# Pairs one place ahead of TensorE, biases as a product, and a ring of six in the attention phase of a graph-network kernel

## Chip, core and metric

The kernel runs on one core of a Trainium2 chip. The metric is the device time of one launch in microseconds (us). All data are float32. TensorE is called PE below, VectorE DVE, ScalarE ACT, GpSimd POOL and SyncE SP, as in the profile.

## What is computed

2500 tokens of 512 channels go through a relational graph network, a linear-attention mixer and a mixture of eight experts. Cut to what matters here:

```python
xn = layernorm(x)
# graph part: one product per relation and direction, then a sum over 20000 edges
H_all = einsum('rod,nd->rno', W_rel, xn) + b_rel[:, None, :]        # 16 products 2500x512x512
agg = segment_sum(H_all[rel, tails], heads) + segment_sum(H_all[rel + R, heads], tails)
g = relu(xn @ W_self.T + b_self + agg)
# mixer: linear attention with 8 heads
z = layernorm(xn) * gamma + beta
q, k, v = split(z @ qkv_w.T + qkv_b)
q, k = elu(q) + 1, elu(k) + 1
kv, k_sum = k^T v per head, sum(k)
out = (q kv) / (q k_sum + 1e-8) @ out_w.T + out_b + xn
x = x + g + out
# then x + experts(layernorm(x)), which the change leaves alone
```

## The kernel before, in words

Tokens are padded to 20 tiles of 128. Every float32 product is made of three products of float32r halves: the operand is split into a high part (ACT copies it to float32r) and a low part (DVE subtracts), and `three` issues high x high, high x low and low x high, for each of four blocks of 128 channels: 12 matmuls of 512 columns.

**Relation phase** (to 1277 us). For 16 relations and the self product PE multiplies 20 tiles each; DVE adds the bias and SP stores the rows in `hh_d` (heads) or `ht_d` (tails). Edges were sorted by destination tile into 372 **pairs** of 128 gathered rows. For pair `st` POOL gathers two sets of rows into `G` (two indirect DMAs); ACT writes their high parts to `spp[st % 2]` (`hi_pair`); DVE writes two one-hot matrices `ohr[st % 2]` and the low parts `Gr` (`st_pre`); PE multiplies them with four matmuls into one bank (`pair`); DVE adds that bank to the accumulator tile (`st_add`). `spp`, `ohr` and the banks are doubled, so all of `hi_pair(st)`, `st_pre(st)` and `st_add(st - 2)` wait until PE has done pair `st - 2`. `G` and `Gr` hold four pairs: the gather of `st` waits for pair `st - 4`. The first 186 pairs lie in the second half of the relation phase, between its products.

**Attention phase** (1277 to 2014 us), 44 steps `it` of 8 places `s`. Each engine runs the same steps and places in its own queue, and each queue is in the order of the code. `stage(it)` says which token tile is at which stage (A to Y), and the stages are the letters in the code. Steps 2 to 21 make K and V of tiles 0 to 19 (stage B) and add to `kv` (C); steps 22 to 41 make Q (stage Q), then its transpose (U), `q kv` and its normalisation (O), and the output product (V, Y). A and L prepare the normalised input of the next tile for both halves. What PE does in a Q step: place 1 the Q product, place 2 the transposes of the next input (A), place 3 the transposes of the last Q (U), place 4 the output product, place 7 the transposes of `on` and the product with `kv`. In a K step: place 0 the `kv` products, 1 the K product, 2 the input transposes, 3 the V product, and in 16 steps two small products with `betw` (places 2 and 6).

The other 186 pairs are spread over steps 2 to 43, four or five a step, behind the work of places 1, 3, 5 and 7, and where there are five of place 0 too; `pair_of_step` says which. **@n** below is the pair of place n, and a step with @0 is a five-pair step. At its place each of ACT, DVE and PE does its share of the pair, after its other work of that place.

The K and Q biases are added by DVE from a broadcast row (`brd`, L1218 and L1223), after which ACT takes `exp` and `relu` (`kE`, `kR`), and DVE makes `kt` of them. The output bias is added by DVE too (L1175).

Of the kernel before, what the change touches and what calls it, by code (L numbers as in the profile page):

```python
# [5 lines left out]
F32 = mybir.dt.float32  # L6
# [21 lines left out]
NP = 2 * SH  # L28
NX = 8
# [24 lines left out]

def pairs_of_tile(q, i):

    if q <= QS:
        return range(0)
    n, first, last = NT * (q - QS - 1) + i, 3, NT * R
    at = [SH * max(0, t - first) // (last - first) for t in (n, n + 1)]  # L60
    return range(*at)
# [10 lines left out]
def pair_of_step(it, s):  # L72

    first, steps = 2, 44
    if it < first or s % 2 == 0 and s:
        return None
    a, b = (SH * (t - first) // (steps - first) for t in (it, it + 1))
    n = b - a
    at = (1, 3, 5, 7, 0)[:n]
    order = sorted(at)  # L80
    return SH + a + order.index(s) if s in order else None
# [7 lines left out]

STEPS = 44  # L90


def build(nc, x, src, dst, et, w_all, b_all, gam_col, bet_col, insT, gate, rmod, gamw, betw, out,
          hh_d, ht_d, xn_d, tab_d):
    with ExitStack() as ctx:
# [29 lines left out]
        msg = sb("msg", [P, 4 * D], I32)  # L125
        HS = sb("HS", [P, HB, D])
# [44 lines left out]
        kR, kb = xb[:, 34, :], xb[:, 35, :]  # L171
# [50 lines left out]
        def even(st):  # L222
            return G[:, 2 * (st % 4), :]

        def odd(st):
            return G[:, 2 * (st % 4) + 1, :]

        def both(T, st):
            return T[:, 2 * (st % 4):2 * (st % 4) + 2, :]
# [3 lines left out]
        def pair_bank(st):  # L233
            return psb[6 + st % 2 if st < SH else st % 2]
# [19 lines left out]
        def zmix(i):  # L254
            return xb[:, 12 + i, :] if i < 16 else (Wraw[:, 0, :], Wraw[:, 1, :], UM[:, 8, :], UM[:, 9, :])[i - 16]
# [41 lines left out]
        def _(sp):  # L297
# [24 lines left out]
            for q in range(NQ):  # L322
                for i in range(NT):
                    if i == 0:
# [3 lines left out]
                        load_b(sp, ORDER[q + 1], (q + 1) % 2)  # L328
# [31 lines left out]
            def step(it, A=None, L=None, B=None, C=None, Q=None, U=None, O=None, V=None, Y=None):  # L360
# [3 lines left out]
                if it == 0:  # L364
# [6 lines left out]
                    for h in range(HB):  # L371
                        sp.wait_ge(S(f"h_out{h}"), 16 * NREL * NT // HB)
                    sp.dma_start(bb[0:NX, :], b_all[WX:WX + NX, :]).then_inc(S("eb_in"), 16)
                    load_bw(0)
                if it % 2 == 0 and 2 <= it <= 14:
                    load_bw(it // 2)
# [4 lines left out]
                if it == 22:  # L381
# [44 lines left out]
        def _(pool):  # L426
# [60 lines left out]
            for st in range(NP):  # L487
# [5 lines left out]
                wait(pool, "st_pe", st - 3)  # L493
                for t, landed, to in ((2 * st, f"g_even{st % 4}", even(st)), (2 * st + 1, f"g_odd{st % 4}", odd(st))):
                    pool.indirect_dma_start(  # L495
                        out=to, out_offset=None, in_=hh_d if st < SH else ht_d,
# [24 lines left out]
        def _(act):  # L521
# [8 lines left out]
            def hi_pair(st):  # L530
                if st == 0:
                    act.wait_ge(S("tb_ok"), 1)
                act.wait_ge(S(f"g_even{st % 4}"), 16 * (st // 4 + 1))
                wait(act, "st_pe", st - 1)
                act.wait_ge(S(f"g_odd{st % 4}"), 16 * (st // 4 + 1))
                act.activation(spp[:, st % 2], both(G, st), ACT.Copy).then_inc(S("st_hi"), 1)  # L536
# [47 lines left out]
            def step(it, A=None, L=None, B=None, C=None, Q=None, U=None, O=None, V=None, Y=None):  # L584
# [10 lines left out]
                for s in range(8):  # L595
                    if s == 1 and A is not None:
# [3 lines left out]
                    if s == 5 and V is not None:  # L600
                        y_res(V)
                    if s == 6 and B is not None:
                        act.wait_ge(S("m_k2"), B + 1)
                        act.activation(kE, kb, ACT.Exp, bias=vbias[:, B:B + 1])
                        act.activation(kR, kb, ACT.Relu, bias=vbias[:, B:B + 1]).then_inc(S("m_e"), 1)
# [846 lines left out]
```

## Time and profile before

| what | us |
|---|---|
| median of 3 runs (2347.67 to 2354.79) | 2353.99 |
| time of the profiled execution | 2343.53 |
| its span | 2341.8 |
| PE, DVE, ACT, POOL busy | 2084.8, 1812.3, 733.5, 1328.0 |
| relation phase, second half, 160 tiles | 650 to 1277 |
| attention phase | 1277 to 2014 |

A row with a start shows one instruction or a run of like ones: start, duration, engine, line, operation, output and input; the brackets give the idle time of that engine before it and what ended it. A matmul's duration is longer than what it occupies PE, since they are pipelined, and so are those of ACT and DVE by about a tenth of a us: what an instruction occupies is read from the start of it to that of the next one.

### The profile page before, as it was taken

To read this page: it belongs to the slowest core of one execution; us is meant where nothing else is said; L and a number is where in the kernel's file an instruction comes from. 1 tells how busy PE (TensorE), PEld (TensorE's weight loads), DVE (VectorE), ACT (ScalarE), POOL (GpSimd) and SP (SyncE) were. 2 spreads that over 40 slices of the span, in tenths; PEclk is the share of its full clock that TensorE was granted. 3 is DMA by queue.
4 is the path that set the end of the run, shared out by engine and by line. 5 is a ranking of instruction groups with operands and counts; after the bars stand their busy time and mean duration, and the time that the engine had idled before them with its cause. 6 is when DMAs were issued, how large, how long until landed. Compare 5 with 4: busy or idle time off the path is not lost. (4 is left out here: it accounts for less than half of the span.)

```text
span 2341.8 us, 29861 instructions
## 1 busy us (share of the span) xinstructions
PE 2084.8 (89%) x9564; PEld 1620.7 (69%) x9564; DVE 1812.3 (77%) x3623; ACT 733.5 (31%) x1022; POOL 1328.0 (57%) x1198
## 2 busy tenths in 40 slices
PE   5999899999999999999998888887688888558995
PEld 4878777777787887878876566666566766456871
DVE  5698988998888888888887576676688888784446
ACT  4100000000023333333332454555466655441110
POOL 1007777777367777777775465576566656103225
PEclk9999999999999999999999799998799999778995
DMA  5533322222067878877878565555565556434547
GB/s 202 177 113 114 113 91 78 90 88 73 21 208 246 247 235 247 248 243 238 249 243 208 179 208 168 172 171 149 157 185 172 179 179 157 140 126 140 165 142 243
DMA packets 175698, 398.54 MB, mean 170 GB/s; under 512 B 35368, under 2 KB 35752, under 8 KB 175544
## 3 DMA queue, kind: packets, MB, share of 16 engines
q0 software_dynamic: 77216, 218.64, 33.4%
q1 hardware_dynamic: 98328, 177.99, 21.6%
q8 instruction: 79, 1.29, 0.2%
q14 instruction: 75, 0.61, 0.1%
HBM read 283.99 MB, written 112.53 MB: 169 GB/s over the span
## 5 line engine op out<-in xcount | busy, mean ns | idle before, releaser
L685 PE MATMUL ps<-Wh,xTh 128*128 128x512 f32 x1600 | 649.1, 406 | 21.5 <-DVE Wl L289 9.8
L687 PE MATMUL ps<-Wh,xTl 128*128 128x512 f32 x1600 | 631.3, 395 | 0.0
L686 PE MATMUL ps<-Wl,xTh 128*128 128x512 f32 x1600 | 631.3, 395 | 0.0
L495 POOL DMA_INDIRECT G<-h_tails,tbl x372 | 431.9, 1161 | 298.4 <-PE ps L716 204.8
L536 ACT ACTIVATE spp<-G 128x1024 fp32r<-128x1024 f32 x372 | 391.9, 1057 | 656.4 <-PE ps L716 305.5
L495 POOL DMA_INDIRECT G<-h_heads,tbl x372 | 458.5, 1233 | 194.6 <-issue 122.2
L1075 DVE TENSOR_TENSOR Gr<-G,spp 128x1024 fp32r<-128x1024 f32 x372 | 454.4, 1222 | 141.0 <-ACT spp L536 140.6
L475 POOL DMA_INDIRECT table_scratch<-msg x333 | 332.3, 998 | 220.6 <-DVE msg L1005 119.3
L715 PE MATMUL ps<-spp,ohr 128*128 128x512 f32 x744 | 313.0, 421 | 123.1 <-DVE acc L1081 121.4
L685 PEld LDWEIGHTS ps<-Wh,xTh 128*128 128x128 f32 x1600 | 305.2, 191 | 93.0 <-DVE Wl L289 10.7
L687 PEld LDWEIGHTS ps<-Wh,xTl 128*128 128x128 f32 x1600 | 304.3, 190 | 67.3
L686 PEld LDWEIGHTS ps<-Wl,xTh 128*128 128x128 f32 x1600 | 305.1, 191 | 62.5
L1066 DVE TENSOR_TENSOR HS<-ps,brd 128x512 f32<-128x512 f32 x320 | 220.5, 689 | 136.0 <-PE ps L687 126.7
L716 PE MATMUL ps<-Gr,ohr 128*128 128x512 f32 x744 | 301.3, 405 | 0.0
L715 PEld LDWEIGHTS ps<-spp,ohr 128*128 128x128 f32 x744 | 142.9, 192 | 193.4 <-DVE Gr L1075 150.5
L1081 DVE TENSOR_TENSOR acc<-ps,acc 128x512 f32 x372 | 254.7, 685 | 9.5 <-DVE acc L1081 5.8
L285 ACT ACTIVATE Wh<-Wraw 128x512 fp32r<-128x512 f32 x80 | 49.5, 623 | 560.7 <-DMA Wraw<-in_w_all 453.3
L1072 DVE TENSOR_TENSOR ohr<-iotaf,tbl 128x256 fp32r<-128x256 f32 x372 | 157.7, 424 | 24.6 <-PE ps L716 24.3
L716 PEld LDWEIGHTS ps<-Gr,ohr 128*128 128x128 f32 x744 | 144.3, 194 | 25.7
L508 POOL DMA_INDIRECT HS<-xn_scratch,fts x47 | 45.3, 963 | 152.6 <-PE ps L891 98.7
L707 PE MATMUL ps<-G 128*128 128x372 f16 x666 | 120.8, 322 | 0.0
L1019 DVE TENSOR_SCALAR G<-G 128x128 f16<-128x128 f16 x333 | 110.5, 332 | 0.0
(263 smaller groups left out, 2423.4 us busy)
## 6 DMA issues: line engine op xcount, KB each, us to landing
h_heads<-HS SPq DMA_DIRECT2D x160, 256.0 KB, 2.0
h_tails<-HS SPq DMA_DIRECT2D x160, 256.0 KB, 3.7
Wraw<-in_w_all SPq DMA_DIRECT2D x84, 256.0 KB, 3.8
xb<-xn_scratch SPq DMA_DIRECT2D x60, 256.0 KB, 3.6
h_heads<-Wraw SPq DMA_DIRECT2D x47, 256.0 KB, 2.0
xb<-in_betw SPq DMA_DIRECT2D x8, 1024.0 KB, 7.2
G<-h_heads,tbl POOLq DMA_INDIRECT x372, 4.6
G<-h_tails,tbl POOLq DMA_INDIRECT x372, 3.9
```

The source lines that it names most:

```text
L475: pool.indirect_dma_start(out=tab_d, out_offset=bass.IndirectOffsetOnAxis(ap=adr[:, c:c + 1], axis=0), in_=pay[:, c, :], in_offset=None).t ...
L495: pool.indirect_dma_start(out=to, out_offset=None, in_=hh_d if st < SH else ht_d, in_offset=bass.IndirectOffsetOnAxis(ap=tbl[:, t, 0:1], a ...
L536: act.activation(spp[:, st % 2], both(G, st), ACT.Copy).then_inc(S("st_hi"), 1)
L685: a = pe.matmul(ps, lh(k), rh(k), start=k == 0, stop=False)
L686: a = pe.matmul(ps, lh(k), rl(k), start=False, stop=False)
L687: a = pe.matmul(ps, ll(k), rh(k), start=False, stop=k == KC - 1)
L715: pe.matmul(ps, ohr[:, st % 2, j, :], spp[:, st % 2, j, :], start=j == 0, stop=False)
L716: a = pe.matmul(ps, ohr[:, st % 2, j, :], Gr[:, 2 * (st % 4) + j, :], start=False, stop=j == 1)
L1066: dve.tensor_tensor(to, psb[i % HB][:], brd[:, q % 2, :], ALU.add).then_inc(S("h_ev"), 1)
L1072: dve.tensor_tensor(ohr[:, st % 2], iotaf[:].unsqueeze(1).to_broadcast([P, 2, P]), loc[:, 2 * st:2 * st + 2, 1].unsqueeze(2).to_broadcast( ...
L1075: dve.tensor_tensor(both(Gr, st), both(G, st), spp[:, st % 2].bitcast(F32), ALU.subtract).then_inc(S("st_lo"), 1)
L1081: dve.tensor_tensor(acc[:, bass.ds(col, D)], pair_bank(st)[:], acc[:, bass.ds(col, D)], ALU.add).then_inc(S("st_ad"), 1)
```

## The change

Four things, all in the attention phase or at its border:

- **Order.** ACT and DVE do their share of a pair one place earlier than PE (`pair_after`), and before their other work of that place. DVE does `st_add(st - 2)` before `st_pre(st)` instead of after it.
- **Number.** Ten pairs fewer lie in the relation phase (176 = `SA`), and 196 in steps 0 to 41 of the attention phase (before 186 in steps 2 to 43).
- **Biases.** The K, Q and output biases come from a matmul with two rows (a high and a low part of the bias, times ones) that opens each accumulation. Three rows are prepared in steps 1 to 3 with four DVE instructions each (`bias_row`). DVE's three bias additions go, ACT reads K and Q from the bank, and two broadcast loads on SP with their waits go.
- **Ring.** From pair 176 on six pairs of gathered rows instead of four. The `betw` loads and products come two steps later.

```diff
+SA = SH - 10
+GA, GB = 4, 6
+PSTEPS = 42
 def pair_of_step(it, s):
-    first, steps = 2, 44
...
+    a, b = ((NP - SA) * t // PSTEPS for t in (it, it + 1))
+    places = sorted((1, 3, 5, 7, 0, 4)[:b - a])
+    return SA + a + places.index(s) if s in places else None
+
+def pair_after(it, s):
+    return pair_of_step(it + (s + 1) // 8, (s + 1) % 8)
...
 # POOL
-                wait(pool, "st_pe", st - 3)
+                g, _, left = ring(st)
+                if left is not None:
+                    pool.wait_ge(S("st_pe"), left + 1)
+                elif st >= SA:
+                    pool.wait_ge(S("h_pe"), NT * NQ)
...
 # ACT, step
                 for s in range(8):
+                    st = pair_after(it, s)
+                    if st is not None:
+                        hi_pair(st)
...
-                    if s == 5 and V is not None:
+                    if s == 6 and V is not None:
                         y_res(V)
...
-                    if s == 6 and Q is not None:
-                        act.wait_ge(S("m_k2"), NT + Q + 1)
-                        act.activation(kE, kb, ACT.Exp)
-                        act.activation(kR, kb, ACT.Relu).then_inc(S("m_e"), 1)
+                    if s == 5 and Q is not None:
+                        act.wait_ge(S("m_k"), NT + Q + 1)
+                        act.wait_ge(S("m_k3"), NT + Q)
+                        act.activation(kE, psb[2][:], ACT.Exp)
+                        act.activation(kR, psb[2][:], ACT.Relu).then_inc(S("m_e"), 1)
...
-                    st = pair_of_step(it, s)
-                    if st is not None:
-                        hi_pair(st)
 # PE
+            def proj(ps, s, q, name, bias=None):
+                if bias is not None:
+                    pe.matmul(ps, onr, HSr[0:2, bias, :], start=True, stop=False)
...
 # DVE
+            def bias_row(j):
+                dve.wait_ge(S("b_rows"), 48)
+                b = HS[0:2, j, :]
+                ch(dve.tensor_copy(bh, b))
+                ch(dve.tensor_tensor(bl, b, bh.bitcast(F32), ALU.subtract))
+                ch(dve.tensor_scalar(bl, bl, ident[0:2, 1:2], None, ALU.mult))
+                dve.scalar_tensor_tensor(HSr[0:2, j, :], bh.bitcast(F32), ident[0:2, 0:1], bl, ALU.mult, ALU.add).then_inc(S("b_row"), 1)
...
             def y(O):
                 dve.wait_ge(S("y_r"), O + 1)
-                ch(dve.tensor_tensor(yb, yb, brd[:, 0, :], ALU.add))
                 dve.wait_ge(S("o_p"), O + 1)
...
                 for s in range(8):
+                    st = pair_after(it, s)
+                    if st is not None:
+                        if st >= SA + 2:
+                            st_add(st - 2)
+                        st_pre(st)
...
-                        dve.tensor_tensor(kb, psb[2][:], brd[:, 1, :], ALU.add).then_inc(S("m_k2"), 1)
+                    if s == 6 and 1 <= it < 4:
+                        bias_row(it - 1)
 # SP, step 22 and 23
-                    sp.wait_ge(S("m_k2"), NT)
-                    load_b(sp, WQ, 1)
...
-                    sp.wait_ge(S("kvs_ok"), 1)
-                    load_b(sp, WO, 0)
```

How the order moves, at the two places that matter. ACT's queue before, from the `exp` and `relu` of a Q step into the five-pair step after it (L536 is `hi_pair`, L566 and L573 the next input, L615 the transposed Q in `qT`, L559 the input of stage A, L582 the output's high part):

```order
L608 ACTIVATE xb<-xb 128x512 [waits m_k2]
L609 ACTIVATE xb<-xb 128x512
L566 ACTIVATE xb<-ps,bcol,gcol 128x128 [waits m_lo,m_tr]
L566 ACTIVATE xb<-ps,bcol,gcol 128x128 x3
L573 ACTIVATE xTh<-xb 128x512 [waits m_k,act_ch]
L615 ACTIVATE xb<-ps 128x512 [waits o_pe,q_tr]
L536 ACTIVATE spp<-G 128x1024 [waits g_odd3,st_pe,g_even3]
L536 ACTIVATE spp<-G 128x1024 [waits g_odd0,st_pe,g_even0]
L559 ACTIVATE xb<-xb,nb,rs 128x512 [waits m_tr,z_in]
```

ACT's queue now at the same place (L558 is `hi_pair`, L599 the residual, L588 and L595 the next input, L642 `qT`):

```order
L635 ACTIVATE xb<-ps 128x512 [waits m_k3,m_k]
L636 ACTIVATE xb<-ps 128x512
L558 ACTIVATE spp<-xb 128x1024 [waits g1_5,st_pe,g0_5]
L599 ACTIVATE xb<-xb,mv,sd 128x512 [waits y_in]
L558 ACTIVATE spp<-G 128x1024 [waits g1_0,st_pe,g0_0]
L588 ACTIVATE xb<-ps,bcol,gcol 128x128 [waits m_lo,m_tr]
L588 ACTIVATE xb<-ps,bcol,gcol 128x128 x3
L595 ACTIVATE xTh<-xb 128x512 [waits m_k,act_ch]
L642 ACTIVATE xb<-ps 128x512 [waits o_pe,q_tr]
```

Both pair copies, of @7 and of the next step's @0, stood behind `qT`, and now stand ahead of the next input and of `qT`.

DVE's queue before, from `kt` (L1232) to the first pair of the next step; L1201 is the low part of the next Q product's input, L1175 and L1177 the output:

```order
L1232 SCALAR_TENSOR_TENSOR xb<-xb 128x512 [waits q_tr,m_e]
L1072 TENSOR_TENSOR ohr<-iotaf,tbl 128x256 [waits st_pe]
L1075 TENSOR_TENSOR Gr<-G,spp 128x1024 [waits st_hi]
L1078 TENSOR_LOAD stoff
L1078 ISA x2
L1081 ISA [waits st_ad,st_pe]
L1081 TENSOR_TENSOR acc<-ps,acc 128x512
L1201 TENSOR_TENSOR xTl<-xb,xTh 128x512 [waits m_hi]
L1175 TENSOR_TENSOR xb<-xb,brd 128x512 [waits y_r]
L1177 TENSOR_TENSOR xb<-ps,xb 128x512 [waits o_p,dve_ch]
```

DVE's queue now, from `kt` (L1268) on; L1245 is the low part of the Q product's input, L1216 the output:

```order
L1268 SCALAR_TENSOR_TENSOR xb<-xb 128x512 [waits q_tr,m_e]
L1108 TENSOR_LOAD stoff
L1108 ISA x2
L1111 ISA [waits st_ad,st_pe]
L1111 TENSOR_TENSOR acc<-ps,acc 128x512
L1102 TENSOR_TENSOR ohr<-iotaf,tbl 128x256 [waits st_pe]
L1105 TENSOR_TENSOR Gr<-G,spp 128x1024 [waits st_hi]
L1245 TENSOR_TENSOR xTl<-xb,xTh 128x512 [waits m_hi]
L1216 TENSOR_TENSOR xb<-ps,xb 128x512 [waits o_p,y_r]
```

The share of @1 (an addition, a one-hot, a low part) now stands ahead of the low part that the Q product of place 1 waits for; before, @7's share stood there, and @1's came behind it.

## Rows read from the trace of the kernel before

**Rows 1.** Stretches: from:to, length, PE, PEld, DVE, ACT, POOL busy, clock, DMA, GB/s.

```profile
900.00:1260.00 360.00, 356.85 (x1542) 287.80 (x1541) 302.20 (x438) 123.94 (x126) 270.54 (x219) 1.00 0.80 241
...
1300.00:1640.00 340.00, 293.92 (x1275) 216.32 (x1275) 229.47 (x327) 180.64 (x274) 206.91 (x174) 0.93 0.56 171
1680.00:1990.00 310.00, 260.53 (x1318) 212.23 (x1319) 268.13 (x426) 186.19 (x283) 194.40 (x174) 0.96 0.60 174
```

**Rows 2.** Waits, 1275 to 1640 us: us in total, times, longest.

```profile
ACT spp L536 <- DMA G<-h_tails,tbl: 65.7, 21, 7.6
```

**Rows 3.** Waits, 1640 to 2012 us.

```profile
PE ps L715 <- DVE acc L1081: 67.9, 41, 10.7
```

**Rows 4.** K and Q bias additions: duration ns min/median/max, first and last start.

```profile
L1218 DVE TENSOR_TENSOR xb<-ps,brd x20: 680/682/692, 1304.3 to 1630.7; 128x512 f32<-128x512 f32 x20
...
L1223 DVE TENSOR_TENSOR xb<-ps,brd x20: 675/682/692, 1663.1 to 1965.7; 128x512 f32<-128x512 f32 x20
```

**Rows 5.** Timeline of PE, one Q step (start, duration, what).

```profile
1840.90 0.60 PE L746 MATMUL ps<-ident,xb 128*128 128x128 f32 x4
1841.34 0.39 PE L817 MATMUL ps<-xb 128*128 128x128 f32 x2
...
1843.34 0.47 PE L715 MATMUL ps<-spp,ohr 128*128 128x512 f32 x1 [0.16 <-DVE acc L1081]
...
1847.34 0.47 PE L715 MATMUL ps<-spp,ohr 128*128 128x512 f32 x1 [2.82 <-DVE acc L1081]
...
1848.35 0.39 PE L685 MATMUL ps<-xTh 128*128 128x512 f32 x1
...
1851.09 0.40 PE L715 MATMUL ps<-spp,ohr 128*128 128x512 f32 x1
...
1852.03 0.60 PE L786 MATMUL ps<-ident,xb 128*128 128x128 f32 x4
```

**Rows 6.** Timeline of ACT, the same Q step.

```profile
1852.28 1.06 ACT L536 ACTIVATE spp<-G 128x1024 fp32r<-128x1024 f32 x1 [1.92 <-PE ps L716]
1853.60 0.63 ACT L608 ACTIVATE xb<-xb 128x512 f32<-128x512 f32 x1 [0.26 <-DVE xb L1223]
...
1854.65 1.49 ACT L566 ACTIVATE xb<-ps,bcol,gcol 128x128 f32<-128x128 f32 x4
...
1856.72 0.58 ACT L615 ACTIVATE xb<-ps 128x512 f32<-128x512 f32 x1
```

**Rows 7.** Timeline of DVE, the same Q step.

```profile
1850.81 0.42 DVE L1072 TENSOR_TENSOR ohr<-iotaf,tbl 128x256 fp32r<-128x256 f32 x1
1851.14 1.22 DVE L1075 TENSOR_TENSOR Gr<-G,spp 128x1024 fp32r<-128x1024 f32 x1
1852.28 0.68 DVE L1081 TENSOR_TENSOR acc<-ps,acc 128x512 f32 x1
1852.88 0.68 DVE L1223 TENSOR_TENSOR xb<-ps,brd 128x512 f32<-128x512 f32 x1
```

**Rows 8.** Timeline of PE, a `betw` product in a K step.

```profile
1481.14 1.02 PE L760 MATMUL ps<-xb 128*8 128x512 f32 x2
```

**Rows 9.** Timeline of all engines at the start of the attention phase.

```profile
1276.72 0.69 DVE L1081 TENSOR_TENSOR acc<-ps,acc 128x512 f32 x1 [0.68 <-PE ps L716]
...
1286.95 0.63 ACT L285 ACTIVATE Wh<-Wraw 128x512 fp32r<-128x512 f32 x1 [0.45 <-DMA Wraw<-in_w_all]
...
1299.72 0.77 PE L685 MATMUL ps<-Wh,xTh 128*128 128x512 f32 x1 [1.34 <-DVE xTl L1201]
```

**Rows 10.** DVE on 8 partitions and 512 columns, by line.

```profile
L1245 DVE SCALAR_TENSOR_TENSOR HS<-HS,g,ps x1: 726/726/726, 1570.4 to 1570.4; 8x512 f32<-8x512 f32 x1
```

**Rows 11.** Timeline, between the K steps and the Q steps.

```profile
1648.37 0.81 ACT L559 ACTIVATE xb<-xb,nb,rs 128x512 f32<-128x512 f32 x1 [8.94 <-DMA xb<-xn_scratch]
...
1663.14 0.69 DVE L1223 TENSOR_TENSOR xb<-ps,brd 128x512 f32<-128x512 f32 x1 [6.52 <-DMA brd<-in_b_all]
```

**Rows 12.** Last outputs of the attention phase, by line.

```profile
L1177 DVE TENSOR_TENSOR UM<-ps,xb x2: 691/692/692, 2007.2 to 2013.2; 128x512 f32<-128x512 f32 x2
```

More of the change, by code:

```diff
@@ L28 @@
 NP = 2 * SH
+SA = SH - 10
+GA, GB = 4, 6
+STEPS = 44
+PSTEPS = 42
 NX = 8
@@ L52, in stored, with ring @@
     return NT * q + i - (NT if q > QS else 0)
+def ring(st):
+    if st < SA:
+        return st % GA, st // GA, st - GA if st >= GA else None
+    n, g = st - SA, (st - SA) % GB
+    before = len(range(g, SA, GA)) if g < GA else 0
+    return g, before + n // GB, st - GB if n >= GB else SA - 1 - (SA - 1 - g) % GA if g < GA else None
 def pairs_of_tile(q, i):
@@ L59, in pairs_of_tile @@
     n, first, last = NT * (q - QS - 1) + i, 3, NT * R
-    at = [SH * max(0, t - first) // (last - first) for t in (n, n + 1)]
+    at = [SA * max(0, t - first) // (last - first) for t in (n, n + 1)]
     return range(*at)
@@ L72, in pair_of_step @@
 def pair_of_step(it, s):
-    first, steps = 2, 44
-    if it < first or s % 2 == 0 and s:
-        return None
[L77 to L81, printed above, removed]
+    if not 0 <= it < PSTEPS:
+        return None
+    a, b = ((NP - SA) * t // PSTEPS for t in (it, it + 1))
[3 more added lines that the diff above has]
+    return pair_of_step(it + (s + 1) // 8, (s + 1) % 8)
 def stage(it):
@@ L220, in build, with raw, low @@
         adr = msg[:, 2 * EC:3 * EC]
[L222 to L229, printed above, removed]
+        def raw(st):
+            g = 2 * ring(st)[0]
+            return G[:, g:g + 2, :] if g < 2 * GA else xb[:, 16 + g:18 + g, :]
+        def low(st):
+            g = 2 * ring(st)[0]
+            return Gr[:, g:g + 2, :] if g < 2 * GA else xTl[:, (g - 4) * D:(g - 2) * D].rearrange("p (a d) -> p a d", a=2)
         loc = tbl[:, :, :].bitcast(F32)
         def pair_bank(st):
-            return psb[6 + st % 2 if st < SH else st % 2]
+            return psb[6 + st % 2 if st < SA else st % 2]
         def xt(T, k, i):
@@ L682, in _, with three @@
         def _(pe):
-            def three(ps, lh, ll, rh, rl):
+            def three(ps, lh, ll, rh, rl, first=True):
                 for k in range(KC):
-                    a = pe.matmul(ps, lh(k), rh(k), start=k == 0, stop=False)
+                    a = pe.matmul(ps, lh(k), rh(k), start=first and k == 0, stop=False)
                     a = pe.matmul(ps, lh(k), rl(k), start=False, stop=False)
@@ L715, in pair @@
                     pe.matmul(ps, ohr[:, st % 2, j, :], spp[:, st % 2, j, :], start=j == 0, stop=False)
-                    a = pe.matmul(ps, ohr[:, st % 2, j, :], Gr[:, 2 * (st % 4) + j, :], start=False, stop=j == 1)
+                    a = pe.matmul(ps, ohr[:, st % 2, j, :], low(st)[:, j, :], start=False, stop=j == 1)
                 a.then_inc(S("st_pe"), 1)
```

94 lines of the change are left out of this document (48 added, 46 removed).

## The prediction

> **What bounds the kernel now.** I read the stretches first. In the relation phase PE is busy for 99% of the time at full clock, so there each matmul counts. In the attention phase no engine is full: in its K half PE has 86%, DVE 67%, ACT 53%; in its Q half PE has 84%, DVE 86%, ACT 60%, at a mean clock of 0.93 and 0.96 [rows 1]. So waits set the time there. In the list of waits, ACT waits 65.7 us for gathered rows in the K half [rows 2], and PE waits 67.9 us ahead of pairs for DVE in the Q half [rows 3]. The steps' length comes from the two bias additions: 19 intervals from 1304.3 to 1630.7 are 17.18 us each (K), and 19 from 1663.1 to 1965.7 are 15.93 us each (Q) [rows 4]. Whatever the change does to a step counts 19 times in each half.
>
> **What a step is made of.** All prices are start to start. PE [rows 5]: a product of 12 matmuls 1848.35 to 1851.09 = 2.74 us, so 0.23 a matmul; a pair 1851.09 to 1852.03 = 0.94; four transposes 0.44; transposes of `on` and product with `kv` 1840.90 to 1843.18 = 2.28. ACT [rows 6]: `hi_pair` 1.06; `exp` and `relu` 1853.60 to 1854.65 = 1.05; next input and `qT` 1854.65 to 1857.30 = 2.65. DVE [rows 7]: one-hot 0.33, low part 1.14, an operation of 512 columns 0.60, so a pair with its addition 2.07. Handing over costs about 0.1.
>
> *Trial on the kernel before.* Laying these out in queue order, with each pair's waits on the pair two before, I get 15.1 us for a Q step of four pairs and 17.2 for one of five. With 4.43 pairs a step (186 over 42) that is 16.0; the rows say 15.93. The stall is the one in the trace: PE waits 2.82 us ahead of a pair for low part and addition [rows 5]. So the method holds for Q steps. For K steps it gives 14.9 against 17.18; the missing 2.3 us are gathers that land late (65.7 us over 20 steps) and the lower clock, which it leaves out.
>
> **The Q half.** The change takes the pairs' stall away: low part and addition are now done a place ahead. What is late next? There are 4.67 pairs a step (196 over 42), so two steps in three have five. In them ACT makes the high part of the next step's @0 *before* the next input and `qT`, and that copy must wait until PE has done @5. PE does nothing between @5 and the work that needs `qT`. Time 0 is the end of @5:
>
> - ACT: copy for @0 0.1 to 1.15, input and `qT` to 3.8. PE starts `on` and `kv` at 3.9 (**stall 3.9**), ends 6.2; @7 to 7.1; @0 to 8.05.
> - The Q product needs its input's low part, which stands in DVE's queue behind the share of @1, which waits for @7. DVE: addition to 7.8, one-hot 8.1; ACT's copy 7.2 to 8.25; low part to 9.5; the input's low part ready at 10.2 (**stall 2.15**).
> - PE: Q product with bias row 2.97 to 13.2; @1 14.1; two sets of transposes 15.0; @3 15.9; output product 18.9; @5 at 19.8.
>
> A five-pair step is thus 19.8 us. In a four-pair step ACT starts the input during the output product, `qT` is 0.8 late, the second stall is gone, and the step is 13.7. Steps 23 to 41 hold 13 fives and 6 fours: 13 x 19.8 + 6 x 13.7 = 340 against 303: **+37 us**. Bounds: +28 (a five at 19.1) to +45 (at 20.4).
>
> *Clock.* The Q half ran at 0.96 [rows 1]: 8% of its 310 us at 1.2 GHz instead of 2.4, some 12 us lost, 0.65 a step, with a stall of 2.8 in the step shown. The stalls become 3.9 and 2.15, close together. I take as much again for each of the 13 steps, **+9**, between 0 and +22 (1.7 a step, half of what the `kv` product and @7 behind the stall would take longer at half clock). The Trainium skill, "TensorE: Matmul & The Clock Gate", section "What's actually happening", says that the clock's default is throttled and that activity releases it; if that bit after each of the 13 stalls, this term would be at its +22 and the sum 13 higher. The row speaks for less: after the 2.82 us gap the next product still ran at 0.23 a matmul [rows 5].
>
> **The K half.** Here DVE loses the bias addition and gets 0.24 pair more. The same copy for @0 stands ahead of the input and of V's copy `vt`, which the next `kv` product needs. From the end of @5: a `betw` product 1.0 [rows 8], @7 ready at 1.5, `vt` at 2.8 (four pairs) or 3.8 (five), `kt` at 4.1 (five), then `kv` 1.8, K product 2.97, `betw`, transposes, V product 2.74, @3, @5. That gives 15.7 and 16.9, a mean of 16.5. The ring of six takes the late gathers away: a slot is asked for again two pairs later, some 7 us. I add 0.4 for the clock: 16.9 against 17.18, 19 times: **-5 us**. Bounds: -17 (16.3) to +12 (17.8, if a third of the unexplained 2.3 stays and the clock falls).
>
> **The border.** Ten pairs leave the relation phase, where PE is full: 10 x 0.94 = **-9.4**. They come back at the start. There the last addition is at 1276.7, V's weights are split at 1287.6, and the first K product starts at 1299.7, 23 us after the first [rows 9]; PE is mostly idle. Now 10 pairs stand ahead of that K product, in ACT's and DVE's queues too. The first can run 13.4 us after the border; each next one costs DVE 2.07 and in twos a chain of 4.3 (copy, low part, matmuls at half clock): nine more end near 33; one `bias_row` and the input's low part bring the K product to 39: **+16** (10 to 20). The cover of idle PE is real but too short.
>
> *Bias rows.* Four chained DVE instructions on 512 columns; the nearest row has 0.73 on 8 partitions [rows 10], so 3 us each. The first is in the sum above. The other two stand ahead of `kt`, which `kv` waits for: +2.1 and +3.0, **+5** (2 to 6). The 60 bias matmuls are inside the steps above.
>
> *Between the halves.* DVE waited 6.52 us for the Q bias's broadcast, and that goes; the late input of 8.94 us stays, since its load still waits behind the output weights [rows 11]. With the pair's copy ahead of that input I get **-8** (-12 to -4).
>
> *The end.* The last Q bias addition is at 1965.7, the last output at 2013.9: 48.2 us [rows 4, 12] for rest of a step, two steps with nine pairs, and a tail. Steps 42 and 43 have no pairs now. What is left: rest of step 41 9.4, then three output products and two transpose groups, chained through normalisation and split, to 26, and 2 for the clock: **-20** (-24 to -16).
>
> **Sum**: +37 + 9 - 5 - 9.4 + 16 + 5 - 8 - 20 = +24.6 us on the profiled execution's 2343.5: 2368, or 1.0105. Its time is 0.45% under the median of the runs, 2354; with the same ratio the median is 2378. All bounds one way give -21 or +76 us; with independent terms I expect 2345 to 2408 in this case.
>
> **Rivals.**
>
> *The pairs' stall goes and nothing follows it (faster).* PE would be its own bound. A K step needs 4.67 x 0.94 + 2.97 + 2.74 + 0.44 + 1.8 + 2.0 = 14.3, a Q step 4.39 + 5.94 + 1.32 + 1.84 = 13.5. Then the halves give -55 and -46, and with the rest -117: 2237. A half of it, 2290, is likelier. For it: PE's only steady wait is ahead of pairs [rows 3], and two engines lose work. Against: the copy for @0 must come after @5 by its double buffer, and PE's queue has nothing else there. It decides at qT's wait: it must be under 1 us in five-pair steps. Chance 0.15.
>
> *The K half gains as much as the Q half loses (no change).* If late gathers were nearly all of the excess and the clock rose to 1, a K step of 15.6 would give -30 instead of -5: -0.4 us in all, 2354. Chance 0.15.
>
> *The clock falls with the stalls (slower still).* Two stalls in each of 13 Q steps and one in each K step: Q +22, K at 17.9 (+14): about +57, 2411. Against: the clock held 0.96 on the mean with stalls like the 2.8 us one [rows 1, 5]. Chance 0.12.
>
> My forecast has 0.58. Of that, 0.04 lie below -0.3% and 0.01 within 0.3%, where most terms go the good way. About 0.3% is what a measurement of this kernel can tell from no change. Faster by more: 0.15 + 0.04 = 0.19; within: 0.16; slower: 0.65. The range of 2335 to 2412 leaves out most of the first rival and the top of the third.
>
> **What would show it.** In the changed kernel: Q steps that alternate between some 13.7 and 19.8 us by their number of pairs; PE waiting some 3.9 us for ACT's `qT` ahead of the transposes of `on`, and 2 us for DVE's input low part ahead of the Q product; almost no wait of PE ahead of pairs; ACT's wait for gathers in the K half mostly gone; K steps near 16.9; the first K product 39 us after the relation phase; no 6.5 us wait for a broadcast; 28 us from the last `exp` of Q to the last output. If five-pair Q steps are under 17 us, the step "what is late next" is wrong.

## The result, and the profile of the changed kernel

The changed kernel takes 2475.07 us (2468.49 to 2476.50), the kernel before 2354.15 in the same comparison: a ratio of 1.0515 (1.0488 to 1.0541 at 95%), slower by 121 us. The profiled execution has a span of 2473.8 us, and a mean granted clock of 0.90.

Stretches of the changed kernel, columns as in [rows 1]: from:to, length, PE, PEld, DVE, ACT, POOL busy, clock, DMA, GB/s. The first lies in the relation phase, the second in the K half and the third in the Q half.

```profile
640.00:1250.00 610.00, 608.65 (x2650) 492.65 (x2649) 500.76 (x756) 201.38 (x206) 440.17 (x351) 1.00 0.76 234
1310.00:1650.00 340.00, 303.40 (x1148) 207.51 (x1148) 201.08 (x284) 156.11 (x236) 204.03 (x162) 0.85 0.53 164
1700.00:2100.00 400.00, 327.80 (x1311) 251.85 (x1310) 257.90 (x404) 190.73 (x296) 229.54 (x180) 0.80 0.48 142
```

The relation phase is as it was. In the halves PE is busy for 89% and 82% of the time, about as before (86 and 84), but at a clock of 0.85 and 0.80 in place of 0.93 and 0.96: the busy share alone hides what happened.

The bias additions of [rows 4] are gone; the first `exp` of a step marks it instead. By line (duration ns min/median/max, first and last start), K above and Q below:

```profile
L630 ACT ACTIVATE xb<-ps,vbias x20: 666/672/674, 1317.3 to 1694.2; 128x512 f32<-128x512 f32 x20
```

```profile
L635 ACT ACTIVATE xb<-ps x20: 577/580/582, 1716.4 to 2116.8; 128x512 f32<-128x512 f32 x20
```

That is 19.84 us a K step (17.18 before) and 21.07 a Q step (15.93 to 15.98 before). The places where the profiled span's 132 us came from, each from first to last event:

| part | before to after, us | difference | forecast |
|---|---|---|---|
| end of the relation phase | 1276.7 to 1261.8 | -15 | -9 |
| from there to the first K product | 23.0 to 47.2 | +24 | +16 |
| first K product to first `exp` | | +2 | 0 |
| 19 K intervals | 17.18 to 19.84 each | +50 | 0 (-5, bias rows +5) |
| last K `exp` to first Q `exp` | 31.2 to 22.2 | -9 | -8 |
| 19 Q intervals | 15.98 to 21.07 each | +97 | +46 |
| last Q `exp` to last output | 46.3 to 28.6 | -18 | -20 |

So the borders came out near the forecast, and both halves far above it.

Waits of the changed kernel (us in total, times, longest), first in the K half, 1310 to 1700 us:

```profile
PE ps L794 <- DVE xb L1263: 22.0, 13, 4.0
...
PE ps L739 <- DVE Gr L1105: 10.3, 13, 1.5
...
PE ps L739 <- DVE xTl L1105: 5.0, 7, 1.5
...
PE ps L765 <- DVE xTl L1245: 4.5, 5, 1.3
```

and in the Q half, 1760 to 2160 us:

```profile
DVE acc L1111 <- PE ps L740: 134.9, 48, 7.1
...
PE ps L773 <- ACT xb L642: 42.4, 16, 3.7
...
PE ps L765 <- DVE xTl L1245: 18.7, 12, 2.1
```

L773 is the transpose of `on`, L739 the first matmul of a pair, L1111 the addition of a pair, L642 `qT`, L765 the bias matmul that opens a product, L1245 the input's low part, L794 the `kv` product and L1263 `kt`. Of ACT's 65.7 us for gathered rows [rows 2] 4.5 us are left in the K half, and PE's 67.9 us ahead of pairs [rows 3] are gone from the Q half. In the Q half DVE now waits for PE, where PE waited for DVE.

One five-pair Q step on PE (start, duration, what):

```profile
1902.93 0.49 PE L765 MATMUL ps<-HSr,xTl 2*128 2x512 f32 x1
1903.35 0.50 PE L709 MATMUL ps<-Wh,xTh 128*128 128x512 f32 x1
1903.69 0.39 PE L710 MATMUL ps<-Wl,xTh 128*128 128x512 f32 x1
...
1906.91 0.39 PE L740 MATMUL ps<-Gr,ohr 128*128 128x512 f32 x1
1911.04 1.11 PE L773 MATMUL ps<-ident,xb 128*128 128x128 f32 x4 [3.74 <-ACT xb L642]
1911.95 0.63 PE L847 MATMUL ps<-xb 128*128 128x128 f32 x2
...
1915.22 0.77 PE L739 MATMUL ps<-spp,ohr 128*128 128x512 f32 x1
1915.79 0.63 PE L740 MATMUL ps<-xTl,ohr 128*128 128x512 f32 x1
...
1918.35 0.63 PE L740 MATMUL ps<-xTl,ohr 128*128 128x512 f32 x1
1920.33 0.49 PE L765 MATMUL ps<-HSr,xTl 2*128 2x512 f32 x1 [1.35 <-DVE xTl L1245]
```

and ACT ahead of the stall:

```profile
1907.39 1.06 ACT L558 ACTIVATE spp<-xb 128x1024 fp32r<-128x1024 f32 x1 [2.43 <-issue]
1908.35 1.49 ACT L588 ACTIVATE xb<-ps,bcol,gcol 128x128 f32<-128x128 f32 x4
...
1910.41 0.58 ACT L642 ACTIVATE xb<-ps 128x512 f32<-128x512 f32 x1
```

Both forecast stalls stand there, and in their places. ACT is idle until PE has done @5 (its last matmul starts at 1906.91 and lasts 0.39; the profile names no releaser and writes "issue"), then makes the copy for the next @0, the next input and `qT`, and PE waits 3.74 us for that (forecast 3.9); then 1.35 us for the input's low part (forecast 2.15). What the forecast lacks is between them. The matmuls of @7 and @0 start 0.43 us apart, not 0.23, so PE is at 1.2 GHz: from 1911.04 to 1918.78 (the last start and 0.43) it takes 7.74 us for what the working had as 2.28 + 0.94 + 0.94 = 4.16. These 3.6 us less the 1 us that the stalls fell short make, with the other small differences, a step of 23.5 us out of the 19.8. By the starts of L635, the steps around it are:

```profile
1812.72 0.58 ACT L635 ACTIVATE xb<-ps 128x512 f32<-128x512 f32 x1
...
1839.32 0.58 ACT L635 ACTIVATE xb<-ps 128x512 f32<-128x512 f32 x1
...
1864.45 0.58 ACT L635 ACTIVATE xb<-ps 128x512 f32<-128x512 f32 x1
...
1878.50 0.58 ACT L635 ACTIVATE xb<-ps 128x512 f32<-128x512 f32 x1
...
1902.24 0.58 ACT L635 ACTIVATE xb<-ps 128x512 f32<-128x512 f32 x1
...
1925.76 0.58 ACT L635 ACTIVATE xb<-ps 128x512 f32<-128x512 f32 x1
```

26.6, 25.1, 14.0, 23.7, 23.5: fives and fours as forecast, the fours at 14.0 (13.7), the fives 4 to 7 us over 19.8.

All of the half clock can be counted in the trace. Of the 776 matmuls of products and pairs in the 19 Q intervals, 197 last 0.55 us or more (the others 0.39 to 0.51) and so occupy PE some 0.20 us longer than at full clock: 39 us. The work on `on` and `kv` takes 4.18 us in ten steps and 2.8 in two, against 2.20 in the others: 21 us more. That is about 60 us in the Q half. In the K half 189 such matmuls of 808 make 38 us. In the kernel before, 69 of 756 and 58 of 796 made 14 and 12 us.

The start of the attention phase (all engines), for [rows 9]:

```profile
1261.79 0.69 DVE L1111 TENSOR_TENSOR acc<-ps,acc 128x512 f32 x1 [0.25 <-PE ps L740]
...
1279.78 0.63 ACT L303 ACTIVATE Wh<-Wraw 128x512 fp32r<-128x512 f32 x1 [2.55 <-DMA Wraw<-in_w_all]
...
1282.66 0.79 PE L739 MATMUL ps<-spp,ohr 128*128 128x512 f32 x1 [15.36 <-DVE Gr L1105]
```

The first pair runs 21 us after the border, not 13.4. It stands on ACT behind the split of V's weights, and the last part of them came 18.0 us after the border, before 10.2 [rows 9]. That is the 8 us by which this term missed.

### The profile page after: what moved, and what is told of

Its sections match the earlier page's. It is cut to its first block and busy times, and to the rows that moved or that the text cites. A ratio compares the mean times of both kernels' runs of the same rounds, so it can differ in the third digit from the quotient of the medians.

```text
span 2473.8 us, 29970 instructions
## 1 busy us (share of the span) xinstructions
PE 2207.7 (89%) x9624; PEld 1692.3 (68%) x9624; DVE 1789.4 (72%) x3576; ACT 729.9 (30%) x1022; POOL 1377.4 (56%) x1198
## 3 DMA queue, kind: packets, MB, share of 16 engines
q0 software_dynamic: 77216, 218.64, 31.2%
## 5 line engine op out<-in xcount | busy, mean ns | idle before, releaser
L709 PE MATMUL ps<-Wh,xTh 128*128 128x512 f32 x1600 | 664.2, 415 | 16.0 <-DVE Wl L307 9.6
L710 PE MATMUL ps<-Wl,xTh 128*128 128x512 f32 x1600 | 641.8, 401 | 0.0
L711 PE MATMUL ps<-Wh,xTl 128*128 128x512 f32 x1600 | 641.6, 401 | 0.0
L558 ACT ACTIVATE spp<-G 128x1024 fp32r<-128x1024 f32 x308 | 325.5, 1059 | 686.6 <-PE ps L740 283.3
L1111 DVE TENSOR_TENSOR acc<-ps,acc 128x512 f32 x372 | 255.0, 685 | 307.1 <-PE ps L740 300.3
L516 POOL DMA_INDIRECT G<-h_tails,tbl x248 | 316.7, 1277 | 224.4 <-PE ps L740 165.7
L1105 DVE TENSOR_TENSOR Gr<-G,spp 128x1024 fp32r<-128x1024 f32 x308 | 375.9, 1220 | 20.6 <-ACT spp L558 19.1
L739 PE MATMUL ps<-spp,ohr 128*128 128x512 f32 x744 | 326.9, 439 | 46.5 <-DVE Gr L1105 34.9
L740 PE MATMUL ps<-Gr,ohr 128*128 128x512 f32 x616 | 255.5, 415 | 0.0
L739 PEld LDWEIGHTS ps<-spp,ohr 128*128 128x128 f32 x744 | 153.1, 206 | 107.3 <-DVE Gr L1105 53.6
L516 POOL DMA_INDIRECT xb<-h_tails,tbl x124 | 157.4, 1269 | 104.4 <-PE ps L740 74.3
L740 PEld LDWEIGHTS ps<-Gr,ohr 128*128 128x128 f32 x616 | 124.9, 203 | 24.3
```

Of the source, the lines that this page charges most:

```text
L516: pool.indirect_dma_start(out=raw(st)[:, j, :], out_offset=None, in_=hh_d if st < SH else ht_d, in_offset=bass.IndirectOffsetOnAxis(ap=tbl ...
L558: act.activation(spp[:, st % 2], raw(st), ACT.Copy).then_inc(S("st_hi"), 1)
L709: a = pe.matmul(ps, lh(k), rh(k), start=first and k == 0, stop=False)
L710: a = pe.matmul(ps, lh(k), rl(k), start=False, stop=False)
L711: a = pe.matmul(ps, ll(k), rh(k), start=False, stop=k == KC - 1)
L739: pe.matmul(ps, ohr[:, st % 2, j, :], spp[:, st % 2, j, :], start=j == 0, stop=False)
```

## The experiments

Theory A is the prediction's mechanism with a larger clock term: a pair's share ahead of its place stands before `qT` and the input's low part in strict queues, PE stalls, and after a stall it runs at 1.2 GHz. The rivals: B, the bias matmuls cost the time; R, the ring or the number of pairs do; D, the stalls alone cost it, whatever the clock. In the recorded expectations A is called Theory C, and B is Theory B.

**The order as before, all else as changed (e3).**

```diff
 # ACT
-                    st = pair_after(it, s)
-                    if st is not None:
-                        hi_pair(st)
...
-                    if s == 6 and V is not None:
+                    if s == 5 and V is not None:
                         y_res(V)
...
+                    st = pair_of_step(it, s)
+                    if st is not None:
+                        hi_pair(st)
```

The `exp` and `relu` go from place 5 back to 6, and DVE's share of a pair goes back likewise, with `st_add` behind `st_pre`.

> The changed kernel with the order of before: ACT and DVE do their share of a pair at PE's place, behind the other work, addition last. Biases, ring and 196 pairs over 42 steps stay. Theory C: qT and vt no longer wait for @5; the stall ahead of pairs comes back; Q step near 16.0 (before 15.93, less two DVE additions, plus 0.24 pair and the bias matmuls), K step near 17; total 2330 to 2360. Theory B: biases stay, so the clock stays near 0.80: over 2420.

2325.9 us, 0.989 (0.985 to 0.993) of before, so 149 us better than the changed kernel. K steps 16.7, Q steps 16.05; PE's long wait for `qT` is gone, and its wait ahead of pairs is back (59.5 us from 1310 to 1980 us). The order is the loss, and the other parts are a gain of 1.1%, a little more than expected.

**The same with the biases on DVE again (e7), and the order alone in the kernel before (e8).**

```diff
 # e8: the kernel before, its ring of four and its numbers of pairs
+                    st = pair_after(it, s)
+                    if st is not None:
+                        hi_pair(st)
...
-                    if s == 5 and V is not None:
+                    if s == 6 and V is not None:
                         y_res(V)
...
```

> The order and the biases both as before; what is left of the change is the ring of six, the ten pairs moved and steps 42 and 43 without pairs. Against the run with the order alone put back (2326) it prices the bias products where the order does no harm. They take 60 additions of 0.6 us off DVE and cost PE some 0.5 us each: expected within 15 us of 2326 (2320 to 2340). If the bias products are what made that run faster than the kernel before: 2350 or more; if they are dear also there: 2300.

> The kernel before, with only the order of the change (ACT and DVE a place ahead, addition first); ring of four, 186 pairs in steps 2 to 43, DVE biases. Steps with @0 are 18 of 42 instead of 28. If the order is the whole loss: the same wait for qT of 3 to 4 us in those steps, five-pair Q steps of 22 to 24 us at a clock under 0.88, total 2400 to 2440. If it takes the other parts to do harm: 2354 or less.

e7: 2329.8 us, 0.991 (0.988 to 0.994), 4 us from e3, within what the comparison can tell. The halves differ more: without the bias products a K step is 0.6 us shorter (16.1) and a Q step 1.1 us longer (17.1), and the two nearly cancel. e8: 2455.4 us, 1.043 (1.038 to 1.049), above what was expected. The waits of e8 in both halves (1310 to 2100 us) show the same stalls at that kernel's lines:

```profile
PE ps L751 <- ACT xb L623: 55.6, 18, 5.7
PE ps L772 <- ACT xb L627: 36.2, 20, 2.3
```

L623 is its `qT`, L627 its `vt`. So R falls as the cause of the loss, and B with it: with neither ring nor new numbers nor bias matmuls the order costs 105 us.

**The biases on DVE again, the order as changed (e4).**

```diff
-                        proj(psb[2][:], 0, QK, "m_k", bias=0)
+                        proj(psb[2][:], 0, QK, "m_k")
...
+                        dve.tensor_tensor(kb, psb[2][:], brd[:, 1, :], ALU.add).then_inc(S("m_k2"), 1)
```

> The changed kernel with the biases added by DVE as before (three additions and the two broadcast loads back, no bias matmuls, no bias rows). Theory C: the stalls of five-pair steps stay, and so does the low clock; 60 matmuls less on PE (0.5 us each in the trace) against 60 additions more on DVE: 2440 to 2475. Theory B: the clock returns to 0.93 or more and the total falls under 2400.

2459.8 us, 1.045 (1.042 to 1.048), inside its range. Q steps are 21.8, no shorter than with the products, K steps 17.75, 2.1 shorter. B falls for the Q half; in the K half the bias product has a share, in that order. About half of the 2.1 us is clock: 89 matmuls of the K half run at half clock, where 189 did.

**Idle matmuls in the stall (e1, e13).** Sixteen matmuls ahead of PE's wait for `qT`, in the steps that a five-pair step follows. They write the bank that the product with `kv` clears next, so nothing computed changes: ACT's and DVE's queues stay as they are, and PE is kept busy.

```diff
                     if s == 7 and O is not None:
+                        pe.wait_ge(S("o_n"), O + 1)
+                        if A is not None and len([r for r in range(8) if pair_of_step(it + 1, r) is not None]) == 5:
+                            for _ in range(16):
+                                pe.matmul(psb[5][:], mxh(1)[:, 0:P], mxh(1), start=True, stop=True, skip_group_check=True)
                         if U is not None:
                             pe.wait_ge(S("q_t"), U + 1)
```

> The changed kernel, with 16 idle matmuls of 512 columns in PE's queue ahead of its wait for qT, in the 12 Q steps that a five-pair step follows. They write a bank that the next product clears, so nothing computed changes. Theory C (the size I missed is half clock behind the two stalls of five-pair steps): 16 x 0.23 = 3.7 us fill the stall of 3.7 us, PE stays at 2.4 GHz, five-pair Q steps fall from some 25 us to some 20, the Q half's clock from 0.80 to over 0.90, total 2475 - 50 to -60 = 2420. Theory B (the two-row bias matmuls hold the clock down, or are dear by themselves): the steps keep their length and the clock stays near 0.80; total 2470 to 2480. A third outcome, that PE work itself is the bound: 12 x 3.7 us more, 2520.

2432.5 us, 1.0335 (1.0306 to 1.0365): 43 us better than the changed kernel, with 192 more matmuls; 50 to 60 were expected. PE in such a step:

```profile
1887.50 3.82 PE L838 MATMUL ps<-xTh 128*128 128x512 f32 x16
1891.41 0.66 PE L773 MATMUL ps<-ident,xb 128*128 128x128 f32 x4
1891.90 0.39 PE L851 MATMUL ps<-xb 128*128 128x128 f32 x2
```

and its stretch in the Q half:

```profile
1730.00:2060.00 330.00, 300.78 (x1419) 233.40 (x1417) 234.49 (x363) 174.62 (x271) 208.91 (x163) 0.95 0.52 153
```

The idle work fills 3.8 us, and the transposes behind it take 0.49 us where they took 0.91. The clock is 0.95 in place of 0.80, most five-pair steps 20.7 us, the fours 14.0 as before. This is what tells A from D: `qT` still comes 3.7 us after @5, and the time behind it is gone, though the second stall even grew (25.5 us in 12 times, from 1740 to 2100 us).

The clock was worth more than the 39 us that the 19 intervals became shorter, since the fill isn't free. PE's waits fall from 73 to 37.5 us and the fill takes 45.8, 10 more together; all other work of PE, taken start to start and without the waits, falls from 327 to 279 us, by 49. e13 does it in the K half as well, with 14 narrower matmuls ahead of `kv`:

> The changed kernel with the idle matmuls of the first run in the Q half, and 14 more of 448 columns (some 2.8 us) in the K half, ahead of PE's wait for kt and vt in each five-pair step; they add to columns of a bank that nothing reads. If half clock behind the stalls is what made K steps 19.8 us instead of my 16.9: the K half's clock rises from 0.85 to over 0.92, K steps fall to 17.5 to 18.5, total 2432 - 25 to -45 = 2387 to 2407. If the bias matmul alone makes the K steps long (its two rows at 0.5 us and the clock with it): K steps stay at 19.8 or grow, total 2430 or more.

2402.6 us, 1.0235 (1.0195 to 1.0276), inside its range and 30 us better than e1 (24 by the ratios to the kernel before). Its stretch of the K half:

```profile
1310.00:1650.00 340.00, 319.42 (x1396) 230.88 (x1396) 215.16 (x304) 165.52 (x250) 220.27 (x173) 0.96 0.57 175
```

K steps are 18.4 (19.84), at 0.96 (0.85). Here the fill takes longer than the wait that it covers: 2.7 us each, where the wait for `kt` was mostly 1.5. Over the 19 intervals waits and fill together cost 16 us more than the waits did, and all other work of PE falls from 336 to 292 us, by 43. So the clock behind the stalls was worth 2.3 us of a K step, and the 1.4 us that the step became shorter are what is left of them.

**The fifth pair at place 4, so that none is at place 0 (e2).**

```diff
-    places = sorted((1, 3, 5, 7, 0, 4)[:b - a])
+    places = sorted((1, 3, 5, 7, 4)[:b - a])
```

> The changed kernel, with the fifth pair of a step at place 4 instead of place 0. No pair's share then stands ahead of qT and vt that waits for @5. Theory C: the qT wait goes, the Q product's wait goes, the clock returns above 0.93; five-pair Q steps cost one pair more than the four-pair ones, 14.0 + 0.9 = 15; mean Q step 14.7 instead of 21.1 (-120 us), K step 17 instead of 19.8 (-50 us); total 2290 to 2320. Theory B: the order was not the cause, only the 3.7 + 2 us of 13 steps go: 2475 - 75 = 2400, clock still near 0.80 to 0.85.

2489.0 us, 1.058 (1.055 to 1.062), somewhat worse than the changed kernel: a miss. Its waits, 1740 to 2100 us:

```profile
PE ps L773 <- ACT xb L642: 36.4, 15, 3.5
PE ps L827 <- DVE xTl L1202: 29.8, 11, 2.7
```

The stall for `qT` stays: now ACT's copy for @7 waits until PE has done @4, behind the output product, and holds `qT` back (in one step @4's last matmul starts at 1896.88 and lasts 0.39, and the copy starts at 1897.36, after 5.35 us idle), and a new stall stands at the output product (L827 behind L1202, the low part of its input). I had tied the stall to place 0; it belongs to any copy that must wait for a late pair and stands ahead of the input. K steps gained (18.5), Q steps lost (23.2).

**Only three shares moved (e5; ACT alone e6, DVE alone e9).** Theory A names the shares that stand in the way: ACT's copy for the next @0, and DVE's shares of @0 and @1. e5 puts the first behind `vt` and `qT`, DVE's share of @0 behind `kt`, and that of @1 behind the input's low part; all other pairs stay one place ahead.

```diff
 # ACT
-                    if st is not None:
+                    if st is not None and s != 7:
                         hi_pair(st)
...
+                    if s == 7 and st is not None:
+                        hi_pair(st)
 # DVE
-                    if st is not None:
+                    if st is not None and s not in (0, 7):
...
```

> The changed kernel with two shares of pairs put behind what they held up: ACT's copy for the next step's @0 comes after vt and qT, and DVE's shares of @0 and @1 come after kt and after the input's low part and the output. All other pairs stay a place ahead. If the two stalls of five-pair steps and the clock behind them are the cause: PE waits under 1 us for qT and for the Q product's input, a five-pair Q step takes 15.5 us and a four-pair one 14.2, a K step about 17; total 2300 to 2320, under the run with the whole order put back (2326). If being ahead has another price: over 2340.

> As the run before it, but ACT's copy alone is moved behind vt and qT; DVE keeps its order. It prices the two stalls apart. Expected: the wait for qT (99.6 us) goes and the Q half's clock rises above 0.92; the wait of the Q product for its input's low part stays at 1.5 to 2 us in 13 steps, so a five-pair Q step takes 17 to 17.5 us; total 2330 to 2360. If the second stall alone keeps the clock down: 2400.

> The changed kernel with DVE's shares of @0 and @1 moved behind kt, the input's low part and the output; ACT keeps its order, so its copy for @0 stays ahead of vt and qT. Expected if the two stalls are separate: PE's wait for qT stays at 3.7 us in some 16 steps with a clock under 0.90 in the Q half, the Q product's wait is gone; Q step 18 to 20 us; K step 17 to 18; total 2370 to 2420. If ACT's copy does harm only together with DVE's order: under 2320.

e5: 2294.6 us, 0.976 (0.972 to 0.980), slightly better than expected. It is the best version of the study, 2.4% faster than the kernel before and 180 us faster than the change as made. Its K steps are 16.5, its Q steps, from the fourth on, 14.0 and 15.0, and PE waits no longer than this (PE timeline, the rows of 25 us that have a wait):

```profile
1885.39 0.65 PE L775 MATMUL ps<-ident,xb 128*128 128x128 f32 x4 [0.25 <-ACT xb L642]
...
1900.36 0.66 PE L775 MATMUL ps<-ident,xb 128*128 128x128 f32 x4 [0.25 <-ACT xb L642]
```

with this stretch:

```profile
1690.00:1930.00 240.00, 236.00 (x1165) 182.46 (x1165) 215.89 (x336) 160.56 (x251) 183.72 (x150) 0.98 0.67 196
```

There PE is busy for 98% of the time at 0.98; over all 19 Q intervals the clock is 0.94. Neither half of the edit gives that. e9 (DVE alone) is 2410.0, 1.023 (1.017 to 1.028), inside its range: the wait for the low part goes, that for `qT` stays (from 1700 to 2060 us 46.0 us in 17 times, 3.7 the longest) and with it five-pair steps of 20 to 24 us. Its stretch of the Q half:

```profile
1685.00:2061.00 376.00, 321.41 (x1320) 247.84 (x1320) 259.21 (x406) 190.16 (x295) 224.51 (x174) 0.81 0.52 147
```

e6 (ACT alone) is 2431.6, 1.034 (1.030 to 1.039), 70 us above what was expected. Its Q steps do fall to 17.2, but its K steps rise to 21.5, by this wait (1310 to 1700 us):

```profile
PE ps L796 <- DVE xb L1265: 37.5, 13, 4.0
```

DVE's share of @0 still stood ahead of `kt` and now waited for a copy that came later. The copy on one engine and what uses it on the next must be moved together.

**What the biases and the ring are worth in e5's order (e10, e11), and an earlier start (e12).** e10 is e5 with DVE adding the biases, e11 is e5 with four pairs of rows:

```diff
 # e11
-GA, GB = 4, 6
+GA, GB = 4, 4
```

> The version with both shares put behind (2295), but with the biases added by DVE as before. It prices the bias products where nothing stalls. In a Q step DVE has 15 us of work or more again, so DVE sets the time: Q step 16 instead of 15.0 to 15.4; K step as before or 0.5 shorter; total 2300 to 2325. If the bias products cost PE more than they give DVE: under 2290.

> The version with both shares put behind (2295), with a ring of four pairs. It prices the ring. In the kernel before ACT waited 65.7 us for gathers in the K half; I gave them 2 us a K step. Expected: ACT's waits for gathers return, K step 17 to 18 instead of 16.5, total 2305 to 2330. If late gathers did not set the K steps: within 6 us of 2295.

> The version with both shares put behind (2295), and with the four pairs of step 0 put ahead of the split of V's weights in ACT's and DVE's queues, two and two, since PE waits 16 us at the start of the phase for the first of them. Expected: the first pair at 8 us after the relation phase instead of 20, the first K product 6 to 10 us earlier, total 2285 to 2290. If the weights' late landing sets the start anyway: 2295.

2363.1 us, 1.004 (1.002 to 1.006), and 2363.2, 1.005 (1.002 to 1.008): each part is worth some 66 to 69 us in this order, far more than I expected, though biases alone gave 4 us in the order of before (e7 to e3). In e11 ACT waits for rows again, from 1310 to 1700 us and then from 1660 to 2010 us:

```profile
ACT spp L558 <- DMA G<-h_tails,tbl: 86.7, 40, 7.1
```

```profile
ACT spp L558 <- DMA G<-h_tails,tbl: 49.7, 28, 3.7
...
PE ps L775 <- ACT xb L642: 25.7, 17, 3.4
```

The K half, where its longest waits are, loses only 12 us (17.2 a step for 16.5). The Q half loses 52 (18.1 for 15.4): there the late rows hold up ACT's queue, `qT` is late again (25.7 us, in e5 6.0) and the clock falls.

In e10 the K steps are shorter (15.6), and all of the loss is in the Q half (19.2 a step), where the stall for `qT` is back. ACT's idle time shows why, by line (busy, mean ns, idle before and its releaser), and PE's wait, 1310 to 2050 us:

```profile
L638 ACT ACTIVATE xb<-xb 128x512 f32<-128x512 f32 x20 | 12.6, 632 | 59.6 <-DVE xb L1276 59.6
```

```profile
PE ps L778 <- ACT xb L645: 59.1, 18, 4.1
```

L638 is the `exp` of Q, L1276 DVE's bias addition: with pairs' shares ahead of it on DVE the addition is late, so are the `exp` and what is queued behind it on ACT, `qT` (L645) among it. So the bias products are worth much where pairs are taken ahead and nothing else holds PE up; with the changed order's stalls they gave nothing (e4). In the Q halves of both, e10 and e11, the clock is down again, to 0.85 and 0.87 from 1700 to 2000 us. e12 takes the first four pairs ahead of V's weights to fill the idle start: 2301.7, 0.979 (0.977 to 0.981), no gain on e5. The first `exp` comes at 1319.4 instead of 1311.8, and this expectation failed. The steps are as in e5. The four pairs do run early and V's weights are split by 1279.1, but then ACT waits for the first input tile:

```profile
1296.77 0.81 ACT L581 ACTIVATE xb<-xb,nb,rs 128x512 f32<-128x512 f32 x1 [15.80 <-DMA xb<-xn_scratch]
```

In e5 that load landed at 1280.4. Why it came 16 us later here, no run shows.

## Why the prediction was right in direction and wrong in size

The forecast was 2378 (2335 to 2412), slower; it is 2475, slower, and outside the range. All bounds one way give -22 us at the low end, not the -21 stated, which changes nothing.

- **What goes.** Right: PE's stall ahead of pairs and ACT's wait for late gathers are gone, but for 15 and 4.5 us in the K half.
- **What is late next.** Right in mechanism and nearly in size: 3.74 and 1.35 us for 3.9 and 2.15; steps alternate by their number of pairs; the fours are 14.0 for 13.7. In the K half 22.0 us in 13 times is 1.7 each, as the working had it (`kt` at 4.1, PE through with @7 at 2.4). e3, e5 and e8 show that the order is the cause.
- **The clock term: the step that failed.** It was +9 with 0 to +22 in the Q half and 0.4 us a step, 8 us, in the K half. Without it the working gives (13 x 19.8 + 6 x 13.7) / 19 = 17.9 us a Q step; measured are 21.07, 61 us more over 19 intervals. The half clock counted in the trace is 60 us there, and e1 took 49 of them away with ACT's and DVE's queues unchanged. In the K half the working without clock was 16.5; measured are 19.84, 63 us more. Counted are 38 us of half clock, and e13 took 43 away, the small matmuls included. So the term was 60 and some 40 us, not 9 and 8. The rest is small and partly cancels: PE's waits for low parts in K steps, which the working didn't have (10.3, 5.0 and 4.5 us), the bias matmuls, 0.3 us dearer each than taken (some 6 and 11 us), and the stalls of the Q half, shorter than forecast.
- **Why it was mis-sized.** I took one row, full speed behind a 2.82 us gap [rows 5], and the mean clock of a half, 0.96 [rows 1], as the price of stalls of that kind. But PE's gap there is no 3.7 us gap, and the bound was "half of what `kv` and @7 would take longer": in the trace the half clock holds over `kv`, @7 and @0, 3.6 us a step instead of 1.7, and in the longest steps (26.4 and 26.6 us) over the Q product too. That the two stalls lie close together, which I gave as the reason, doesn't matter: e9 has only the first, and a clock of 0.81 and five-pair steps of 20 to 24 us all the same. The Trainium skill, "TensorE: Matmul & The Clock Gate", section "What's actually happening", has the throttled clock as the default, which activity releases; the trace of the changed kernel agrees with it, with matmuls 0.43 us apart behind the stall, and I gave it too little weight. Even with it the prediction had the term at +22 and the sum 13 higher, too low as well, since the bound on what runs at half clock was too short.
- **The trial was met in part by luck.** The layout left the clock out and gave 16.0 for the Q step of the kernel before, where the rows say 15.93. But 0.7 us of that step were half clock (14 us in 19 steps), so the layout held something else too long by as much, and its agreement was no sign that the clock costs nothing.
- **The third rival** (clock falls with the stalls, 2411) was what happened, and it too was short by 64 us, as its Q +22 and K at 17.9 used the same bound.
- **Borders.** End -18 (-20), between the halves -9 (-8), relation -15 (-9.4), start +24 (+16). The start missed the late load of V's weights; where the other 5 us of the relation phase come from is not known. The three bias rows took 2.5 us each, as taken (3):

```profile
1300.41 0.41 DVE L1176 CAST xTl<-HS 2x512 fp32r<-2x512 f32 x1
...
1302.12 0.74 DVE L1179 SCALAR_TENSOR_TENSOR HSr<-xTl,ident,xb 2x512 fp32r<-2x512 f32 x1
```

- **The first rival** (2237 to 2290, nothing follows) is nearly what e5 reached, 2295, once three shares were out of the way. The gain was there in the change; its order gave it away.

What stays open: the part of the 2.1 us a K step that the bias products cost in the changed order (e4) and that isn't clock, about 1 us; in the other orders they cost 0.6 (e3 and e7) and 0.9 (e5 and e10). Nothing was tried that splits it.

## What to carry to other kernels

Work that is taken ahead of its place in an in-order queue must be followed to the first instruction behind it on each engine: if the work taken ahead waits for a late event, all behind it waits too, and what feeds TensorE next belongs in front. Price a stall of TensorE with the work behind it at half clock, from rows behind a gap as long as the one expected, and not by the gap alone; idle matmuls in the stall are a cheap way to measure that share. The fill itself costs time where it is longer than the stall, so read the gain from the other work of TensorE, not from the total alone. And try parts of a change again after its order is mended: the bias products were worth 4 us in the order of before and some 3% in e5's, and there the ring is worth as much, though in the order of before ring and new numbers of pairs together gave 0.9% (e7).

## What the runs showed of the hardware

A matmul with a weight block of two rows cost no less than a full one, and here more: start to next start 0.42 us (1902.93 to 1903.35) in a stream where full ones of 512 columns take 0.23, and the first full one behind it 0.34. Two extra matmuls in a Q step are therefore some 1.1 us and not 0.46. A product without one, behind a pair in the kernel before, goes on at 0.23:

```profile
1848.12 0.39 PE L716 MATMUL ps<-Gr,ohr 128*128 128x512 f32 x1
1848.35 0.39 PE L685 MATMUL ps<-xTh 128*128 128x512 f32 x1
1848.58 0.39 PE L686 MATMUL ps<-xTl,xTh 128*128 128x512 f32 x1
```

Whether the two rows or the change of operands costs that, no run tells.

One stall of 3.7 us of PE in each five-pair step of 20 to 24 us was enough to have the Q half at a mean granted clock of 0.81 (e9), where two of 3.74 and 1.35 us gave 0.80. In the step shown the half clock cost about as much as the first stall (3.6 us against 3.74), and in the longest steps more. Behind each wait of 3.74 us the work on `on` and `kv` took longer, 4.18 us in ten of twelve; in the four-pair steps, behind waits of 0.25 us, it took 2.20. Work of no use in the gap (192 matmuls, e1) made the kernel 43 us faster.
